# A deformable convolution with experts: the offset convolution's five rounds of a patch in one slot instead of five

## The diff under test

All rounds of a patch are issued in one slot (slots 1, 8, 15, 22, 29 of a strip); ScalarE's copy moves to the slot behind; the adds stand at slots 4, 11, 18, 25, 33, and the six table chunks at 3, 9, 14, 19, 24, 31, so none shares a slot with a row of rounds. The first pass over image 0 is not touched.

```diff
-CHUNK_FROM, CHUNK_SLOTS = 9, 5
-PART_SLOTS = PART_ROUNDS + 2
+PART_AT = [1, 8, 15, 22, 29]
+ADD_AT = [4, 11, 18, 25, 33]
+CHUNK_AT = [3, 9, 14, 19, 24, 31]
...
-def chunk_beside(l):
-
-    c, rest = divmod(l - CHUNK_FROM, CHUNK_SLOTS)
-    return c if rest == 0 and 0 <= c < CHUNKS else None
+def beside(slots, l):
+
+    return slots.index(l) if l in slots else None
...
-                        if step.table is not None and chunk_beside(l - 1) is not None:
-                            copy_chunk(STRIPS * step.table + s, chunk_beside(l - 1), p_table)
-                        if step.table is not None and l < PART_SLOTS * COLS and l % PART_SLOTS == PART_ROUNDS:
-                            copy_part(COLS * (STRIPS * step.table + s) + l // PART_SLOTS, p_part, part[:, :])
+                        if step.table is not None and beside(CHUNK_AT, l - 1) is not None:
+                            copy_chunk(STRIPS * step.table + s, beside(CHUNK_AT, l - 1), p_table)
+                        if step.table is not None and beside(PART_AT, l - 1) is not None:
+                            copy_part(COLS * (STRIPS * step.table + s) + beside(PART_AT, l - 1), p_part, part[:, :])
...
-            def offset_part(q, l):
-                j, i = divmod(l, PART_SLOTS)
-                g = COLS * q + j
-                if i == 0:
-                    pe.wait_ge(part_copied, START + g)
-                if i < PART_ROUNDS:
+            def offset_part(q, j):
+
+                pe.wait_ge(part_copied, START + COLS * q + j)
+                for i in range(PART_ROUNDS):
                     part_round(j, i, strip, p_part)
-                elif i == PART_ROUNDS + 1:
-                    add_parts(g, j, part, p_offs)
...
-                            if chunk_beside(l) is not None:
-                                table_turn(q, chunk_beside(l))
-                            if l < PART_SLOTS * COLS:
-                                offset_part(q, l)
+                            if beside(CHUNK_AT, l) is not None:
+                                table_turn(q, beside(CHUNK_AT, l))
+                            if beside(ADD_AT, l) is not None:
+                                add_parts(COLS * q + beside(ADD_AT, l), beside(ADD_AT, l), part, p_offs)
+                            if beside(PART_AT, l) is not None:
+                                offset_part(q, beside(PART_AT, l))
```

## The computation

```python
def _deform_conv_layer(x, w_off, w_deform):
    offsets = _offset_conv(x, w_off)          # 3x3, 256 -> 18 channels
    ...
    val = (wy0 * wx0)[:, None] * gather(y0, x0) + (wy0 * wx1)[:, None] * gather(y0, x0 + 1) + (wy1 * wx0)[:, None] * gather(y0 + 1, x0) + (wy1 * wx1)[:, None] * gather(y0 + 1, x0 + 1)
    wk = w_deform.reshape(Cout, C, KK)
    return jnp.einsum('bckhw,ock->bohw', val, wk)

x = x + _L0_conv_ref(_gn(x), L0_conv_w_off, L0_conv_w_deform)
x = x + _L1_conv_ref(_gn(x), L1_conv_Wr, L1_conv_We, L1_conv_Ws, 1)   # top-1 of 4 experts, plus shared
```

## Baseline

| what | value |
|---|---|
| median time | 3578.56 us |
| span of the profiled execution | 3569.3 us |
| PE, DVE, ACT, POOL busy | 93%, 79%, 48%, 60% |
| PE L643 (offset rounds) busy | 269.7 us, 3024 matmuls, mean 402 ns |
| PE L614 idle before, for DVE L839, 460 to 2560 us | 81.6 us |
| ACT L457 waiting for gathers, 150 to 740 us | 153.5 us |
| DMA share, 150 to 740 us | 0.94 |
| DMA share, 800 to 1540 us | 0.91 |

### Profiler output for the unedited kernel

One profiled execution on the slowest core, in us unless ns is written; L12 is line 12 of the kernel. 1 busy time (PEld: TensorE's weight loads), 2 busy tenths in 40 slices (PEclk: granted clock), 3 DMA queues, 4 the chain that ended last, 5 costly groups with the idle time before them and its releaser, 6 DMA issues. The chain is left out here.

```text
span 3569.3 us, 65877 instructions
## 1 busy us (share of the span) xinstructions
PE 3315.9 (93%) x19896; PEld 2625.6 (74%) x19896; DVE 2813.0 (79%) x7051; ACT 1727.8 (48%) x3249; POOL 2147.8 (60%) x2312
## 2 busy tenths in 40 slices
PE   6798898888999999999899999999999999999899
PEld 3466566656777777777778777677788878788788
DVE  3588878879787888879888778788898988888643
ACT  3455555555454545454445445455455545555310
POOL 0377777767565656565556555566667767777200
PEclk9899999999999999999999999999999999999999
DMA  7899999999789999899889989899899898989301
GB/s 255 284 374 352 342 329 346 370 386 369 266 304 336 315 318 327 306 347 332 290 305 334 310 301 312 293 312 331 298 339 342 321 336 300 343 312 342 136 30 44
DMA packets 338785, 1087.62 MB, mean 305 GB/s; under 512 B 36816, under 2 KB 91632, under 8 KB 338192
## 3 DMA queue, kind: packets, MB, share of 16 engines
q0 software_dynamic: 259200, 943.83, 73.8%
q1 hardware_dynamic: 79248, 139.86, 11.0%
HBM read 1000.23 MB, written 83.33 MB: 304 GB/s over the span
## 5 line engine op out<-in xcount | busy, mean ns | idle before, releaser
L839 DVE SCALAR_TENSOR_TENSOR corners<-corners,weight 128x256 f32<-128x256 f32 x5400 | 2239.7, 478 | 459.4 <-ACT corners L457 451.5
L429 POOL DMA_INDIRECT corners<-table,entry x1800 | 1991.1, 1106 | 1013.0 <-PE p_turn L614 546.2
L629 PE MATMUL p_acc<-val,wdef 128*128 128x256 f32 x7200 | 1736.0, 385 | 16.4 <-DVE x L851 15.7
L629 PEld LDWEIGHTS p_acc<-val,wdef 128*128 128x128 f32 x7200 | 1318.5, 193 | 165.3 <-DVE x L851 16.9
L457 ACT ACTIVATE corners<-corners,small,weight 128x256 f32<-128x256 f32 x1800 | 1008.8, 594 | 422.8 <-DMA corners<-table,entry 420.8
L466 ACT ACTIVATE val<-p_turn 128x512 f32<-128x512 f32 x900 | 533.8, 593 | 1126.6 <-PE p_turn L614 1091.5
L614 PE MATMUL p_turn<-idn,corners 128*128 128x128 f32 x3600 | 594.3, 283 | 155.9 <-DVE corners L839 137.2
L614 PEld LDWEIGHTS p_turn<-idn,corners 128*128 128x128 f32 x3600 | 423.4, 145 | 348.1 <-DVE corners L839 157.6
L743 PE MATMUL p_moe<-xm,wexp 128*128 128x256 f32 x1800 | 481.1, 390 | 0.0
L743 PEld LDWEIGHTS p_moe<-xm,wexp 128*128 128x128 f32 x1800 | 326.6, 190 | 105.1 <-issue 68.3
L643 PE MATMUL p_part<-strip,woff 128*32 128x256 f32 x3024 | 269.7, 402 | 8.7 <-ACT strip L482 8.7
(11 more groups left out here) (98 smaller groups left out, 1431.6 us busy)
## 6 DMA issues: line engine op xcount, KB each, us to landing
table<-turned SPq DMA_DIRECT2D x240, 224.0 KB
corners<-table,entry POOLq DMA_INDIRECT x1800, 6.1
xin<-x_in_dram SPq DMA_DIRECT2D x20, 1280.0 KB, 10.0
x<-x_in_dram SPq DMA_DIRECT2D x20, 1280.0 KB, 10.3
out_dram<-x SPq DMA_DIRECT2D x20, 1280.0 KB, 8.0
wdef<-w_deform_dram SPq DMA_DIRECT2D x1, 2304.0 KB, 9.4
table<-strip SPq DMA_DIRECT2D x8, 168.0 KB
wexp<-w_expert_dram SPq DMA_DIRECT2D x1, 1024.0 KB, 10.6
```

What stands on the lines that cost most here:

```text
L429: nc.gpsimd.indirect_dma_start(corners[:, local % RING, :], None, tables[step.sample][:, :], bass.IndirectOffsetOnAxis(ap=entry[j][:, t, k ...
L629: mm = nc.tensor.matmul(p_acc[j % 2][:, PIX * m:PIX * (m + 1)], wdef[:, HALVES * k + h, P * m:P * (m + 1)], val[:, l % 2, h, :], start=(k ...
L839: nc.vector.scalar_tensor_tensor(out=acc, in0=corners[:, unit, CH * c:CH * (c + 1)], scalar=weight[j][:, t, k, c:c + 1], in1=acc, op0=ALU. ...
```

## Measured

The kernel now needs 1.4% less time.

The changed kernel took 3522.85 us (median of 4 runs, 3517.94 to 3529.71), the kernel before beside it 3574.68 us: 52 us less by the medians. The ratio is 0.9861, with a 95% interval of 0.9832 to 0.989.

A forecast was written before the change was run, and what follows sets the result against it. Gathers and blends were taken to bind the first step, TensorE the second and third. Gains of 4 and 65 us, 69 in sum, took 3578.6 us to about 3510 us, range 3465 to 3545 us.

The forecast's parts named there:

- The main cause: Offset rounds, all three steps: same matmuls, four of five width changes disappear, about 1.5 us of TensorE time less a patch.
- The price of the row: Slot with all five rounds: 2.36 us as in the first table pass, against at least 3.85 us for single rounds.
- The steps with experts: Second and third step: TensorE binds, 33.3 to 31.8 us a patch; 1.3 of 1.5 us taken, 50 patches, 65 us.
- The first step: Step for sample 0: gathers and blends bind, so only 0.1 to 0.2 us a patch is gained, 4 us.
- the strongest way to the other side: Gather stream: each row makes a 0.3 us hole, 75 patches lose 22 us, kernel 3600 us; slower given 0.04.
- Moved chunks and later adds: Table chunks and adds in new slots: the same work in other slots, should cost nothing.

## Afterwards

### Why the prediction was right, and where it missed

The forecast was 3510 us, in a range of 3465 to 3545 us, against a kernel before of 3578.6 us. Measured were 3522.85 us against 3574.68 us: 52 us less, where 69 us were forecast.

- **The main cause.** The prediction said that the same matmuls are issued and only changes between full-width work (128 output columns) and quarter-width work (32) disappear. That holds for the gain, which is made in the two steps that also run the experts. With all five rounds kept in one slot, and chunks and adds in their new slots, but each round set between two full-width matmuls, the kernel took 3593.1 us, no faster than the kernel before (3574.3 us), and the steps for samples 1 and 2 took 853.0 and 850.6 us (849.3 and 849.8 us before, 821.9 and 817.8 us with the rounds in one row). One change of width there and back costs about 0.31 us (a round and two conv matmul records took 1.21 us in turn, 0.90 us when each stood among its own kind); a patch has one in place of five.
- **The price of the row.** The prediction put five single rounds at 3.85 us and a row of five at 2.36 us, a saving of 1.5 us a patch. The second figure was too small: it came from the pass over image 0 ahead of the first deformable step, where it spans the row alone, while between the conv and an experts' group the row's edges add 0.2 us to its neighbours. A slot with a row lasts 5.58 us and one without 3.03 us, so the row costs 2.55 us and the saving is 1.3 us.
- **The steps with experts.** The prediction held that TensorE sets their pace, without a gap between its slots, and took 1.3 of 1.5 us for 50 patches, 65 us, as gathers and blends would come near. TensorE was busy for 754.6 of the 770 us from 920 to 1690 us before. (Its wait for blended corners of 81.6 us, given for 460 to 2560 us in the table of the kernel before, is that of 460 to 2900 us; to 2560 us it is 70.3 us.) With the change in these two steps alone the kernel was 66 us faster (ratio 0.9815, 0.9778 to 0.9851), of which the profile shows 60 us in these steps. The sum was right, but partly by luck, since the discount had another reason than the one given: TensorE's saving was 1.3 us, and 60 us are 1.2 us a patch, so hardly any of it was lost to the gathers.
- **The first step is the term that failed.** The prediction gave it 0.1 to 0.2 us a patch, 4 us of gain, since gathers set the pace there. With the change in that step alone the kernel took 3590.7 us against 3574.3 us, 16 us slower (ratio 1.0049, 1.0028 to 1.0069). The prediction had such a loss only as the strongest way to the other side, with 22 us as its size and this reason: during the row TensorE frees no gather buffer, so the gather stream gets a hole. The size was near, the reason was not borne out. With three and two rounds in neighbouring slots the first step was as long (773.3 against 773.0 us), and with the row in it but the chunks near their old slots it took 757.7 us, with the whole kernel at 0.9819 of the kernel before. And from 140 to 860 us GpSimd waited no longer for TensorE to free a buffer: 64.1 us, for 64.8 us before.
- **Moved chunks and later adds cost nothing**, the prediction said. In the steps with experts that held. In the first step the new chunk slots did no visible harm with the rounds spread over five slots (759.8 us), but did beside the bunched rounds: in eleven profiles the first step took 756 to 762 us in the four kernels that lack one of the two, and 767 to 795 us in the seven that have both. Why they cost time together stays open. The new slots also bring the next strip's 1280 KB residual load forward from slots 37 to 39 to slots 34 to 37. With that load held back the kernel took 3527.9 us, for 3547.0 us without on the same chip, but the intervals of the two touch, the profiled step is no shorter (775.3 and 775.1 us), and the time is lost before the load is issued: slots 0 to 32 took 16 us more than before, the slots behind them 5 us less. TensorE waited 107.0 us for blended corners in that step, for 84.7 us before, and ran 94 us of it at the lower clock, for 69 us; whether the clock is part of the cause was not tested.

The loss of 16 us and the gain of 66 us make a gain of 50 us, against 52 us measured.

### What to carry to other kernels

Here matmuls that use a quarter of the columns were cheap in company and dear alone: 0.47 us for a round in a row against 0.77 us between full-width matmuls. Keep those of one shape together where TensorE sets the pace, and price a row by the slot that holds it, its neighbours included. In a step that goes at the pace of its gathers the same regrouping gave nothing that could be measured (the kernel took 0.9819 of its time before with it there, 0.9815 without), and together with the table chunks, which moved beside it, it cost time; make such a change step by step and time each step alone.

### What was unexpected in the hardware

The last, half-filled round costs as much as a full one: the slot with its four matmul records lasted 3.80 us in the kernel before, and the two slots ahead of it, with eight, 3.80 and 3.82 us. Two of the four quarters standing idle saved nothing.

GpSimd's gather instruction is usually over in 0.94 us, but single ones last 2 to 8 us. In the kernel with the whole change, but the first step's last chunk back in slot 34, one of 8.41 us ended 0.8 us after the end of a run of 23 VectorE blends that followed each other without a gap. Counted from that trace's records, 69 of the 73 gathers over 2 us began in a run of blends and ended 0.8 us after its end (a run has no gap over 0.06 us). But 499 gathers began in such a run with over 1.9 us still to go, and 453 of them were not held, so a further condition is missing. The Trainium skill, page "SBUF — State Buffer", section "SBUF: two separate sides", tells of VectorE instructions in a 2-port mode that keep GpSimd from writing descriptors until they end. The traces show gathers that end only behind a run of blends; they don't show that the blends run in such a mode, and no run here took the blends away to test it.

A wait of TensorE can cost more than its length. Behind a wait of 9.95 us its granted clock was 0.50, and the next group of eight conv matmuls took 3.62 us in place of 1.89 us.
